# Which engine adds epsilon to the variance in nine layer norms: from GpSimd to VectorE

## Chip, cores and metric

One Trainium2 chip, 8 cores. Each core runs the same program on its own 4 of the 32 batches; nothing is exchanged between cores. The metric is the device time in microseconds of the slowest core, the median of several runs.

## What is computed

Two layers of a gated model with cross-attention on x (32 batches of 128 rows by 128 columns) and a context (32 x 77 x 128). Each layer adds an attention and a feed-forward block to x, and every block begins with a layer norm:

```python
def _layernorm(x, axis=-1, eps=1e-05):
    m = jnp.mean(x, axis=axis, keepdims=True)
    v = jnp.var(x, axis=axis, keepdims=True)
    return (x - m) / jnp.sqrt(v + eps)
...
x = x + jnp.tanh(g_xattn[0]) * _L0_xattn_ref(_layernorm(x, axis=-1), ctx_1024, ...)
x = x + jnp.tanh(g_ffn[0]) * _L0_ffn_ref(_layernorm(x, axis=-1), ...)
x = x + jnp.tanh(g_xattn[1]) * _L1_xattn_ref(_layernorm(x, axis=-1), ctx_1024, ctx_1024, ...)
x = x + jnp.tanh(g_ffn[1]) * _L1_ffn_ref(_layernorm(x, axis=-1), ...)
```

The first attention has 16 heads with rotary angles, the second has one head. The first feed-forward block is a mixture of 8 experts between two sigmoid layers and ends with a layer norm of its own. The second is a mixture of 8 experts with a shared one, each a product of three matrices with sigmoid(h1) * h1 * h2.

## The kernel before, in words

Every engine has a program written out by hand, and they meet through semaphores. A core's 4 batches are taken in two groups of two, except in the first norm, which takes all four. In order of time: the first norm (a0), queries, keys and values, then the first attention in 16 units of 4 heads (to about 38 us); the first feed-forward block for group 0 (norm f, 8 experts numbered 0 to 7, final norm d), the second attention of group 0 (norm a) interleaved with the experts of group 1 (numbers 8 to 15), norm b, and from 73 us the second feed-forward block, 48 chunks of 128 hidden columns (24 for each group). Into the first 24 chunks the rest of group 1 is worked: norms d, a and b.

A norm is a `Norm` object. `vector_moments` (line 116) has VectorE take the statistics of each tile (line 110) and then the mean and variance (line 114, BATCH_NORM_AGGREGATE in the rows). `pool_inverse` (line 122) has GpSimd add epsilon (line 125, TENSOR_SCALAR) and raise to the power -0.5 (line 128, TENSOR_TENSOR with a tile of -0.5). VectorE's `vector_rows` (line 133) then subtracts the mean and multiplies by the inverse; for norm d this is done in two steps, `tail_centre` (line 1014), which needs the mean only, and `tail_add` (line 1023), which needs the inverse and adds to x. TensorE turns the rows (line 139) and ScalarE copies them out (line 144). One semaphore per norm, `steps`, counts 2n + 2 steps: n statistics, n moments, the addition, the power; n is 2, for a0 it is 4. There are nine calls: a0 once, f, d, a and b for two groups each.

What stands behind the moments on VectorE: the rows (a0); the maximum and the shift of attention unit 15 (f, group 0; lines 936 and 942); the first gated product of the experts (f, group 1; line 1000); `tail_centre` (d); `front_input_low(1)` (a, group 0; line 988) and the next product and sum (a, group 1; lines 1115 and 1142); the gated products 10 and 11 (b, group 0; line 1000); a product (b, group 1; line 1115).

What GpSimd does between: the second part of the exponentials in units 0 to 12 (line 595), the low halves of the weights that are split into two parts (`piece_low_`, line 600, each of 768 columns except for the small ones), the zeroing of the selection tiles (lines 630 and 643), two DMAs for them (lines 634 and 650), and the bias additions to x (lines 607 and 614). SP issues nearly all other DMAs and plays no part in the norms.

TensorE's expert n (lines 1470, 1471: hidden layer; 1482: gate spread over the rows, line 1498: out) makes its gate only when VectorE's gated product n - 2 is done, and then the out product of expert n - 2. In the last block TensorE makes two products of three matmuls per chunk (lines 305 to 307); the second of chunk n needs VectorE's product n - 2 (line 1115). The lines 1643 are the down projection.

Of the kernel before, what the change touches and what calls it, by code (L numbers as in the profile page):

```python
# [37 lines left out]
EPS = 1e-5  # L38

ALU = mybir.AluOpType  # L40
# [47 lines left out]
class Norm:  # L88
# [27 lines left out]
    def vector_moments(self, nc, dve, g):  # L116
        for t in range(self.n):
            self.vector_stat(nc, g, t)
        for t in range(self.n):
            self.vector_moment(nc, dve, g, t)  # L120

    def pool_inverse(self, nc, pool, g, exponent):
        v, y = (self.work[:, k, g * self.n:(g + 1) * self.n] for k in (0, 2))
        pool.wait_ge(self.steps.sem, self.steps.upto(g, 2 * self.n))
        nc.gpsimd.tensor_scalar(v, self.mv[:, g * self.n:(g + 1) * self.n, 1], 1.0, EPS, ALU.mult, ALU.add)\
            .then_inc(self.steps.sem, 1)
        pool.wait_ge(self.steps.sem, self.steps.upto(g, 2 * self.n + 1))
        nc.gpsimd.tensor_tensor(y, v, exponent[:, 0:self.n], ALU.pow).then_inc(self.steps.sem, 1)

# [1779 lines left out]
```

## Time and profile before

| | |
|---|---|
| median of 3 runs | 142.36 us (142.29 to 142.41) |
| profiled execution | 142.32 us, span of its slowest core 140.5 us |
| spans of the 8 cores | 139.9 to 140.5 us |
| TensorE, matmuls | 131.0 us busy (93%) |
| VectorE | 104.6 us (74%), 345 instructions |
| ScalarE | 71.6 us (51%), 169 instructions |
| GpSimd | 51.8 us (37%), 63 instructions |
| granted TensorE clock | 0.998 to 1.000 on every core |

The page and the answers below come from one profiled execution, on its slowest core, core 1. Times are microseconds from the span's start unless ns is written. The engines are PE (TensorE's matmuls), PEld (its weight loads, which overlap the matmuls), DVE (VectorE), ACT (ScalarE) and POOL (GpSimd). In a timeline row there stand the start, the time taken, the engine, the line, the operation, what it writes and reads, the shape and how many instructions were merged into the row; in brackets how long the engine was idle before, and what ended that. `ring`, `w1h`, `w2h` are pieces of weights and their high halves.

### The profile page before, as it was taken

How to read it: one execution, taken by the hardware profiler on the slowest of the kernel's cores; microseconds unless marked ns; L12 is line 12 of the kernel's file. 1: busy time of each engine (PE TensorE's matmuls, PEld its weight loads, DVE VectorE, ACT ScalarE, POOL GpSimd, SP SyncE). 2: the span in 40 equal slices, each digit the busy share in tenths (PEclk: the TensorE clock that was granted, in tenths of full speed). 3: DMA queues.
4: the chain of work that ended last, by engine and by line, in shares of the span. 5: the costliest groups of instructions: out<-in, count | busy, mean ns of one | idle time of the engine just before them, and what ended most of it. 6: DMA issues, size and time to landing. Idle time of an engine off the chain costs nothing.

```text
span 140.5 us, 3066 instructions; the slowest of 8 cores (139.9 to 140.5 us)
## 1 busy us (share of the span) xinstructions
PE 131.0 (93%) x1013; PEld 112.5 (80%) x1013; DVE 104.6 (74%) x345; ACT 71.6 (51%) x169; POOL 51.8 (37%) x63
## 2 busy tenths in 40 slices
PE   6986999998998999898999999979999999999992
PEld 2464778887784888545798999979999999999992
DVE  0489999989889761685878798699869757766673
ACT  3053799887765795625855753432333433332330
POOL 8506688688170979622750257200200000000000
PEclk9999999999999999999999999999999999999999
DMA  3768996000024299000000000000000010000001
GB/s 122 169 175 193 269 314 249 0 0 7 0 45 178 69 290 245 26 0 2 5 0 0 0 0 5 0 5 0 5 0 0 5 37 0 0 7 0 0 0 37
DMA packets 4929, 8.64 MB, mean 61 GB/s; under 512 B 655, under 2 KB 2704, under 8 KB 4896
## 3 DMA queue, kind: packets, MB, share of 16 engines
q1 hardware_dynamic: 4690, 8.10, 20.2%
q0 software_dynamic: 80, 0.29, 0.7%
q8 instruction: 8, 0.13, 0.4%
q10 hardware_dynamic: 144, 0.07, 0.2%
q14 instruction: 7, 0.06, 0.1%
HBM read 8.19 MB, written 0.26 MB: 60 GB/s over the span
## 4 chain that ended last, share of the span: by engine, by line
PE 74%; DVE 12%; issue 5%; ACT 4%; POOL 2%; DVEq 0%; POOLq 0%; ACTq 0%
PE bank L1643 14%; PE bank L305 8%; PE bank L306 8%; PE bank L307 8%; PE bank L1342 5%; PE bank L1353 5%; PE bank L1498 5%; PE bank L1364 3%; DVE a_ss L942 2%; DVE a_mx L936 2%; PE bank L1482 2%; PE bank L139 1%; PE bank L1622 1%; PE bank L1523 1%; PE bank L1470 1%
## 5 line engine op out<-in xcount | busy, mean ns | idle before, releaser
L794 ACT ACTIVATE si<-bank 128x256 f32<-128x256 f32 x48 | 18.5, 385 | 32.3 <-PE bank L307 32.3
L1643 PE MATMUL bank<-l_w,gated 128*128 128x128 f32 x192 | 28.6, 274 | 0.0
L1115 DVE TENSOR_TENSOR gated<-bank,si 128x256 f32<-128x256 f32 x48 | 20.1, 419 | 6.9 <-ACT si L794 6.1
L1643 PEld LDWEIGHTS bank<-l_w,gated 128*128 128x128 f32 x192 | 25.1, 190 | 0.0
L305 PE MATMUL bank<-xh,w1l 128*128 128x256 f32 x48 | 17.9, 373 | 0.0
L595 POOL TENSOR_TENSOR a_p<-a_p 77x512 f16<-77x512 f32 x13 | 14.9, 1153 | 3.7 <-ACT a_p L685 3.3
L1342 PE MATMUL bank<-idle 128*128 128x512 bf16 x37 | 12.8, 461 | 1.2 <-DVE idle L1179 1.2
L306 PE MATMUL bank<-xl,w1h 128*128 128x256 f32 x48 | 13.6, 282 | 0.0
L307 PE MATMUL bank<-xh,w1h 128*128 128x256 f32 x48 | 13.5, 281 | 0.0
L307 PE MATMUL bank<-xh,w2h 128*128 128x256 f32 x48 | 13.4, 278 | 0.0
L306 PE MATMUL bank<-xl,w2h 128*128 128x256 f32 x48 | 13.4, 278 | 0.0
L305 PE MATMUL bank<-xh,w2l 128*128 128x256 f32 x48 | 13.4, 278 | 0.0
L1353 PE MATMUL bank<-a_kb,a_qz 128*128 128x308 f32 x32 | 11.7, 452 | 1.3 <-DVE a_qz L1163 1.1
L682 ACT ACTIVATE a_p<-bank 77x512 f32<-77x512 f32 x16 | 9.5, 594 | 2.9 <-PE bank L1364 2.6
L600 POOL TENSOR_TENSOR w1l<-ring,w1h 128x768 fp32r<-128x768 f32 x4 | 7.3, 1832 | 9.5 <-DVE router_parts L289 7.0
L1125 DVE TENSOR_TENSOR gated<-bank,gated 128x256 f32<-128x256 f32 x16 | 6.7, 420 | 5.0 <-PE bank L1622 5.0
L1142 DVE SCALAR_TENSOR_TENSOR x<-bank,l_gx,x 128x128 f32<-128x128 f32 x32 | 9.6, 341 | 1.1 <-PE bank L1643 0.5
L1364 PEld LDWEIGHTS bank<-const,a_ss 128*77 128x77 f32 x64 | 7.9, 147 | 2.7 <-DVE a_ss L942 0.5
L1364 PE MATMUL bank<-const,a_ss 128*77 128x128 f32 x64 | 9.7, 273 | 0.4 <-ACT a_p L685 0.4
L685 ACT ACTIVATE a_p<-bank 77x512 f16<-77x512 f32 x16 | 9.4, 588 | 0.0
L306 PEld LDWEIGHTS bank<-xl,w1h 128*128 128x128 f32 x48 | 9.2, 192 | 0.1
L1498 PE MATMUL bank<-gated,we 128*128 128x256 f32 x32 | 9.3, 384 | 0.0
(215 smaller groups left out, 314.1 us busy)
## 6 DMA issues: line engine op xcount, KB each, us to landing
ring<-in_w SPq DMA_DIRECT2D x8, 384.0 KB, 9.6
l_w<-in_w SPq DMA_DIRECT2D x4, 384.0 KB, 7.9
wf<-in_wf SPq DMA_DIRECT2D x1, 526.5 KB, 4.4
ring<-in_ws SPq DMA_DIRECT2D x2, 256.0 KB, 6.3
we<-in_ws SPq DMA_DIRECT2D x1, 512.0 KB, 7.8
a_wa<-in_wa SPq DMA_DIRECT2D x3, 128.0 KB, 4.1
wl<-in_wl SPq DMA_DIRECT2D x1, 265.0 KB, 4.6
x<-in_x SPq DMA_DIRECT2D x1, 256.0 KB, 3.0
```

The lines of the kernel that those rows point to most:

```text
L305: nc.tensor.matmul(out, w_low, m_high, start=start, stop=False)
L306: nc.tensor.matmul(out, w_high, m_low, start=False, stop=False)
L307: return nc.tensor.matmul(out, w_high, m_high, start=False, stop=stop)
L595: nc.gpsimd.tensor_tensor(p2[:, u % 4, :], p32[:, u % 2, :], p1[:, u % 4, :], ALU.subtract)\
L794: nc.scalar.activation(si[:, n % 2, :], bank_h1[n % 2][:, 0:GT], ACT.Silu).then_inc(si_ready.sem, 1)
L1115: nc.vector.tensor_tensor(out, bank_h2[n % 2][:, 0:GT], si[:, n % 2, :], ALU.mult)\
L1142: nc.vector.scalar_tensor_tensor(out=x[:, b, :], in0=sum_at(k, t), scalar=tg[:, 3:4] if e is None else gx[:, g, t, e:e + 1], in1=x[:, b, : ...
L1342: nc.tensor.matmul(bank[:, :], idle[:, 0:128], idle[:, :], start=True, stop=True)
L1353: nc.tensor.matmul(bank_s[u % 2][:, 0:NQ * S].rearrange("t (j s) -> t j s", j=NQ), qz[:, c, b * T:(b + 1) * T], kb[:, :, b, :], start=True ...
L1364: last = nc.tensor.transpose(bank_t[u % 2][0:S, j * T:(j + 1) * T], ss[:, u % 3, j, :], ident)
L1498: nc.tensor.matmul(bank_y[:, 0:GT], we2[:, e * 2 * M0:(e + 1) * 2 * M0], hp[:, n % 3, :], start=False, stop=e == E0 - 1).then_inc(y_made.s ...
L1643: made = nc.tensor.matmul(sum_at(k, t), ag[:, n % 4, t * T:(t + 1) * T], w3[:, c * 128:(c + 1) * 128], start=first and (final or t == 0), ...
```

## The change

VectorE adds epsilon behind its moments, with a wait for the last moment of the same norm; GpSimd waits for that step and does the power. The count of steps stays.

```diff
@@ -118,12 +118,13 @@
             self.vector_stat(nc, g, t)
         for t in range(self.n):
             self.vector_moment(nc, dve, g, t)
+        v = self.work[:, 0, g * self.n:(g + 1) * self.n]
+        dve.wait_ge(self.steps.sem, self.steps.upto(g, 2 * self.n))
+        nc.vector.tensor_scalar(v, self.mv[:, g * self.n:(g + 1) * self.n, 1], 1.0, EPS, ALU.mult, ALU.add)\
+            .then_inc(self.steps.sem, 1)
 
     def pool_inverse(self, nc, pool, g, exponent):
         v, y = (self.work[:, k, g * self.n:(g + 1) * self.n] for k in (0, 2))
-        pool.wait_ge(self.steps.sem, self.steps.upto(g, 2 * self.n))
-        nc.gpsimd.tensor_scalar(v, self.mv[:, g * self.n:(g + 1) * self.n, 1], 1.0, EPS, ALU.mult, ALU.add)\
-            .then_inc(self.steps.sem, 1)
         pool.wait_ge(self.steps.sem, self.steps.upto(g, 2 * self.n + 1))
         nc.gpsimd.tensor_tensor(y, v, exponent[:, 0:self.n], ALU.pow).then_inc(self.steps.sem, 1)
```

## Rows read from the trace of the kernel before

**Rows 1.** The page: the chain that ended last, by engine

```profile
PE 74%; DVE 12%; issue 5%; ACT 4%; POOL 2%; DVEq 0%; POOLq 0%; ACTq 0%
```

**Rows 2.** Groups by line: the additions of norm b (mean ns)

```profile
L125 POOL TENSOR_SCALAR b_norm_work<-b_norm_mv 128x2 f32<-128x2 f32 x2 | 0.4, 191 | 9.4 <-DVE b_norm_mv L114 9.3
```

**Rows 3.** Timeline, VectorE: dependent small steps of the router

```profile
63.54 0.17 DVE L275 RECIPROCAL router_tot<-router_tot 128x2 f32<-128x2 f32 x1
...
63.74 0.18 DVE L281 TENSOR_TENSOR router_d<-router_em,router_tot 128x16 f32<-128x16 f32 x1
```

**Rows 4.** Timeline, 60.1 to 60.9 us: VectorE and GpSimd at once

```profile
60.12 0.42 DVE L988 TENSOR_TENSOR cs<-c,cs 64x256 fp32r<-64x256 f32 x1
60.25 0.35 POOL L125 TENSOR_SCALAR a_norm_work<-a_norm_mv 128x2 f32<-128x2 f32 x1 [1.55 <-DVE a_norm_mv L114]
...
60.69 0.69 POOL L128 TENSOR_TENSOR a_norm_work<-a_norm_work,exponent 128x2 f32<-128x2 f32 x1
...
60.87 0.28 DVE L227 TENSOR_TENSOR router_eq<-router_lg 128x128 f32<-128x128 f32 x1
```

**Rows 5.** Groups by line, VectorE: 154 columns by two operations (mean ns)

```profile
L1063 DVE TENSOR_TENSOR l_ex<-l_ex 128x154 f32<-128x154 f32 x2 | 0.6, 320 | 0.1
...
L1051 DVE TENSOR_SCALAR l_ss<-l_ex 128x154 f32<-128x154 f32 x1 | 0.2, 229 | 0.0
```

**Rows 6.** Timeline around norm f, group 0

```profile
33.41 1.15 POOL L595 TENSOR_TENSOR a_p<-a_p 77x512 f16<-77x512 f32 x1 [0.39 <-ACT a_p L685]
...
33.94 0.30 DVE L114 BATCH_NORM_AGGREGATE f_norm_mv<-f_norm_stats 128x2 f32<-128x6 f32 x2
...
34.16 0.45 DVE L936 TENSOR_REDUCE a_mx<-bank 128x4 f32<-128x308 f32 x1
...
35.30 0.43 PEld L1364 LDWEIGHTS bank<-const,a_ss 128*77 128x77 f32 x4 [0.45 <-DVE a_ss L942]
...
35.68 0.60 DVE L133 TENSOR_SCALAR f_xn<-x,f_norm_mv,f_norm_work 128x128 f32<-128x128 f32 x2 [0.56 <-POOL f_norm_work L128]
```

**Rows 7.** Timeline around norm f, group 1

```profile
46.38 0.30 DVE L114 BATCH_NORM_AGGREGATE f_norm_mv<-f_norm_stats 128x2 f32<-128x6 f32 x2
46.60 1.84 POOL L600 TENSOR_TENSOR w1l<-ring,w1h 128x768 fp32r<-128x768 f32 x1
46.67 0.79 DVE L1000 TENSOR_TENSOR gated<-bank,si 128x256 f32<-128x256 f32 x2
...
47.16 0.19 PEld L1482 LDWEIGHTS bank<-gt,sel 128*128 128x128 f32 x1
```

**Rows 8.** Timeline around norm d, group 0

```profile
55.82 1.82 POOL L600 TENSOR_TENSOR w2l<-ring,w2h 128x768 fp32r<-128x768 f32 x1
...
57.12 0.25 DVE L114 BATCH_NORM_AGGREGATE d_norm_mv<-d_norm_stats 128x2 f32<-128x6 f32 x2
...
58.74 0.62 DVE L1023 SCALAR_TENSOR_TENSOR x<-dn,d_norm_work,x 128x128 f32<-128x128 f32 x2 [0.73 <-POOL d_norm_work L128]
```

**Rows 9.** Timeline around norm b, group 0

```profile
67.53 1.83 POOL L600 TENSOR_TENSOR w1l<-ring,w1h 128x768 fp32r<-128x768 f32 x1 [2.52 <-DVE tot L1077]
...
68.85 0.30 DVE L114 BATCH_NORM_AGGREGATE b_norm_mv<-b_norm_stats 128x2 f32<-128x6 f32 x2
...
69.07 0.75 DVE L1000 TENSOR_TENSOR gated<-bank,si 128x256 f32<-128x256 f32 x2
...
69.55 0.39 PE L1482 MATMUL bank<-gt,sel 128*128 128x256 f32 x1 [0.22 <-DVE gated L1000]
```

**Rows 10.** Timeline around norm d, group 1

```profile
79.98 1.83 POOL L600 TENSOR_TENSOR w1l<-ring,w1h 128x768 fp32r<-128x768 f32 x1 [7.01 <-DVE router_parts L289]
...
80.55 0.30 DVE L114 BATCH_NORM_AGGREGATE d_norm_mv<-d_norm_stats 128x2 f32<-128x6 f32 x2
...
81.37 0.41 DVE L1115 TENSOR_TENSOR gated<-bank,si 128x256 f32<-128x256 f32 x1
...
82.57 0.19 PEld L305 LDWEIGHTS bank<-xh,w2l 128*128 128x128 f32 x1
```

## The prediction

> **What bounds the kernel now.** I read the chain that ended last first. TensorE carries 74% of it, VectorE 12%, GpSimd 2% [rows 1], so a VectorE instruction costs time where TensorE waits for what stands behind it, and the GpSimd addition was worth something only where its result ended a wait. Then I read the additions themselves, nine executions of line 125, and the timeline of every engine around each of the nine norms: who ended VectorE's wait for the inverse, what VectorE does directly behind the moments, and what GpSimd is doing when the moments are ready.
>
> **The parts of the change.** Removed from GpSimd: nine additions of 128x2 (one of 128x4), 192 ns by their spans [rows 2]. What counts on a chain is start to start, 0.27 us, as the power cannot start before the addition is done. Added to VectorE: nine additions, each with a wait for the moment just in front of it. The nearest rows are the dependent steps of the router: the reciprocal of 128x2 starts at 63.54, what reads it at 63.74 [rows 3], 0.20 us for a dependent pair. I take 0.20 us of VectorE per norm where nothing else holds it. Below, it could be the bare slot of such a small instruction, about 0.1 us (two moments that don't wait for each other take 0.25 to 0.30 us together [rows 6, 8]), if the wait lies in the shadow of something else; above, see the next part. GpSimd's power keeps a wait, for the same count, now posted by VectorE. No DMA and no queue of SP's is moved.
>
> **Does a GpSimd instruction hold the new addition?** The trace shows the two engines holding each other once. VectorE's difference at 60.12 reads two SBUF tiles until 60.54; GpSimd's addition, begun at 60.25, ends at 60.60, 0.35 us instead of 0.19, just behind it [rows 2, 4]. The other direction is not shown: no VectorE instruction of this kernel that would use the second path runs under a long GpSimd instruction. Under GpSimd's power (60.69 to 61.38) a two-input comparison of VectorE starts at 60.87 and is done in 0.28 us [rows 4], so it is not held; but the power reads two columns only, where the low halves of the weights read 768 [rows 7]. And an immediate tensor_scalar does use a second path here: over 154 columns it takes 0.23 us, a tensor_tensor of the same width 0.32 [rows 5], so about two elements per cycle. So the hold is bounded by nothing (below) and by the rest of the running GpSimd instruction (above). I take nearly the upper end, because the one row that shows the two engines meeting shows the later one waiting for the earlier one's end.
>
> The Trainium skill states this as a rule (SBUF — State Buffer, section Who interferes with whom): of a VectorE instruction in a two-port mode and a GpSimd instruction, the one that issues first keeps the shared pair for its whole length and the other fully blocks. Its page VectorE: DVE Perf Modes, section What auto-detection actually checks, puts an instruction with one source and destination in SBUF and even counts into such a mode, which is what the new additions are. It speaks against this change; by it the time is the sum below, without it the sum of the first rival. The trace agrees in the direction that it shows (0.35 us against 0.19), and the power's row does not show it in the other.
>
> **The sum, norm by norm.** GpSimd is idle at the first norm of all, at both norms a and at the second norm b, so only the 0.20 us counts there, of which more below. In five places it is in the middle of a long instruction.
>
> - Norm f, group 0: moments end at 34.24, GpSimd's subtraction at 34.56 [rows 6]. The new addition is held 0.32 us, and the row maximum behind it (34.16) starts some 0.5 us later, so TensorE's transposes of unit 15 (weights at 35.30, released by ScalarE with about 0.1 us to spare) start 0.4 later. The power starts where it did, f_xn at 35.68 as before, and TensorE's turn of it is pushed by 0.2. ScalarE's last exponentials stand behind that turn. Term +0.2.
> - Norm f, group 1: moments end at 46.68; GpSimd began a split of 768 columns at 46.60 that ends at 48.44 [rows 7]. Hold 1.76 plus 0.20. Directly behind stands the first gated product of the experts (46.67), for which TensorE's gate of expert 2 waits: weights at 47.16, the product done at 47.09, 0.07 us to spare. From there to the end of the experts TensorE has no gap to give back, and GpSimd's own queue (bias, splits) waits for rows that VectorE makes behind product 4. Term +1.9.
> - Norm d, group 0, and norm a, group 0: moments end at 57.37, GpSimd's split at 57.64 [rows 8]. Hold 0.27, then the addition: what GpSimd no longer does itself it now waits for, so the power and the residual at 58.74 stay where they are. Norm a then adds its 0.20 with GpSimd idle, in front of the difference at 60.12 [rows 4], for which the second group's experts wait, and ahead of the rows of a. Term +0.2.
> - Norm b, group 0: moments end at 69.15, the split at 69.36 [rows 9]. Hold 0.21 plus 0.20; behind it product 10 (69.07), for which TensorE already waits, idle 0.22 us until 69.55. Term +0.4 at the most; the rows of b (wait for the power) come no later. I take +0.35.
> - Norm d, group 1, and norm a, group 1: moments end at 80.85, the split that began at 79.98 at 81.81 [rows 10]. Hold 0.96 plus 0.20, so the product at 81.37 ends at 82.95 instead of 81.79; TensorE needs it at 82.57. That is 0.4 at once, and VectorE, 1.16 us late, has two more sums, two more norm steps and the rows of a to catch up. Between 0.4 and 1.16; I take +0.8.
> - The first norm (its rows are not what TensorE waits for, the key weights are) and norm b, group 1 (the product behind it is asked for a chunk later): nothing. If these covers are gone they cost 0.20 each.
>
> Sum 0.2 + 1.9 + 0.2 + 0.35 + 0.8 = 3.45 us. The profiled execution took 142.32 us (span 140.5), the median of the runs is 142.36: 0.04 above. 142.32 + 3.45 = 145.8; as a hold may end some tenths before the GpSimd instruction's written end, I say 145.7. Late next would be TensorE on VectorE's products in the experts, at the place of the 1.9.
>
> **Rivals.** (1) No hold: two columns are too few, or the paths don't meet. Then the power starts earlier where GpSimd was busy, and VectorE is 0.20 later behind each moment. Norm f, group 0: the rows gain up to 0.27, TensorE's turn, which now waits for the second row, 0.15 of it. Norm f, group 1: ScalarE's result, not VectorE, releases the first product, so +0.12. Norms d and a, group 0: -0.25 from the residual's wait of 0.73 [rows 8], +0.20 from norm a: -0.05. Norm b, group 0: +0.15, on TensorE's wait for product 10. Norms d and a, group 1: the product's margin of 0.8 us (81.79 to 82.57 [rows 10]) covers it, the rows of a later +0.1. Sum +0.17: 142.5 us. For it: the power's row. Against: the held addition.
> (2) Faster: the new addition costs VectorE no more than its slot of 0.1 us, in the shadow of waits that are there anyway, and both places where VectorE waits for the power (35.68, 0.56 us idle; 58.74, 0.73 us idle [rows 6, 8]) gain 0.27 in full. 0.54 less 0.1 in norms a and b each: -0.34, 142.0 us. It decides if TensorE's wait at 69.55 and the product at 46.67 don't move by more than 0.1 each. Little speaks for it, since the addition reads what the moment wrote last and so can't slip under it.
> (3) The hold exists but only the long one matters: norm f, group 1 alone, 144.2 us. This is inside the likeliest case's own range.
>
> **How the numbers follow.** Hold: 0.60, predicted 145.7, its own range 144.0 to 146.6 (only the long hold and little else, to full holds with VectorE's delay of 1.16 at norm d passed on whole, and 0.5 for order changes). No hold: 0.33. Faster: 0.07. A measurement of this kernel can tell about 0.2%, 0.28 us. Of rival 1's 0.33 two thirds lie within that. So faster 0.07, same 0.22, slower 0.71. The range reaches down through the first rival, 142.1, and up to 146.6.
>
> **What would show it.** In the profile after: the new VectorE addition with a mean far over 0.2 us, or an idle gap in front of it that ends with GpSimd's instruction; in norm f, group 1, near 48.4 us; a TensorE gap of nearly 2 us in front of the third expert's gate. Without the hold: all nine additions near 0.17 us within 0.1 us behind the moments, powers 0.25 us earlier behind busy GpSimd stretches, and the first product of the experts 0.1 to 0.2 us later. The prediction is wrong if the product that starts at 46.67 now starts before 47.2 then.

## The result, and the profile after

The changed kernel takes 145.74 us (median of 6 runs, 144.69 to 146.45) beside 142.38 us for the kernel before on the same chips; the ratio is 1.0233, with a 95% interval of 1.0212 to 1.0253. The time forecast was 145.7. Runs in which the cores of one die show a far lower clock throughout (157 to 159 us; they occur with the kernel before as well) are left out of every figure here. The profiled execution took 145.94 us, its slowest core (core 2) 144.1 us. Section 4 of its page, beside [rows 1], shows where the chain went: from TensorE to VectorE.

```profile
PE 69%; DVE 17%; issue 5%; ACT 4%; DMA 2%; POOL 1%; DVEq 0%; ACTq 0%; POOLq 0%
```

The groups by line of VectorE (core 2) hold the added instruction, now line 123 (number, busy us, mean ns, idle before):

```profile
L123 DVE TENSOR_SCALAR f_norm_work<-f_norm_mv 128x2 f32<-128x2 f32 x2 | 2.0, 1024 | 0.1
...
L123 DVE TENSOR_SCALAR d_norm_work<-d_norm_mv 128x2 f32<-128x2 f32 x2 | 1.1, 564 | 0.1
...
L123 DVE TENSOR_SCALAR b_norm_work<-b_norm_mv 128x2 f32<-128x2 f32 x2 | 0.4, 188 | 0.1
...
L123 DVE TENSOR_SCALAR a_norm_work<-a_norm_mv 128x2 f32<-128x2 f32 x2 | 0.3, 170 | 0.1
```

All write two columns, and at both norms a, where GpSimd is idle, they take 170 ns. At norms f and d the means are 1024 and 564: a duration that grows without more work is a wait inside the instruction, called a hold below. The timeline of core 1, whose clock stayed at 1.00, shows for what. These rows answer to [rows 7] (norm f, group 1):

```profile
46.14 0.30 DVE L114 BATCH_NORM_AGGREGATE f_norm_mv<-f_norm_stats 128x2 f32<-128x6 f32 x2
46.36 1.81 POOL L601 TENSOR_TENSOR w1l<-ring,w1h 128x768 fp32r<-128x768 f32 x1
...
46.47 1.73 DVE L123 TENSOR_SCALAR f_norm_work<-f_norm_mv 128x2 f32<-128x2 f32 x1
...
48.11 0.74 DVE L1001 TENSOR_TENSOR gated<-bank,si 128x256 f32<-128x256 f32 x2
...
48.58 0.39 PE L1483 MATMUL bank<-gt,sel 128*128 128x256 f32 x1 [1.38 <-DVE gated L1001]
```

GpSimd's split began 0.11 us ahead of the addition, and the addition ends with it (48.20 and 48.17). TensorE stands still for 1.38 us. At norm d, group 1 (core 2, answering to [rows 10]) the addition behaves in the same way, 0.96 us and an end 0.02 behind GpSimd's:

```profile
82.92 1.84 POOL L601 TENSOR_TENSOR w1l<-ring,w1h 128x768 fp32r<-128x768 f32 x1 [7.41 <-DVE router_parts L290]
```

```profile
83.82 0.96 DVE L123 TENSOR_SCALAR d_norm_work<-d_norm_mv 128x2 f32<-128x2 f32 x1
```

There is a second loss that the sum did not have. After TensorE's gap the granted clock of some cores falls to its lower level, 1.2 GHz in place of 2.4, for about 3.4 us; this is called a fall below. The windows query for 49.0 to 52.5 us, first core 1, then core 2 (busy us and number of each engine, then the granted clock, DMA share and GB/s):

```profile
49.00:52.50 3.50, 3.50 (x23) 3.24 (x22) 2.07 (x6) 2.92 (x7) 0.67 (x2) 1.00 1.00 243
```

```profile
49.00:52.50 3.50, 3.50 (x14) 3.03 (x13) 1.26 (x4) 1.82 (x4) 0.54 (x1) 0.52 0.91 278
```

TensorE did 23 matmuls in the one and 14 in the other, in the same time. In the six runs the clock fell on 0 to 4 of the 8 cores (mean clock 0.988 over their span), on two in most; their spans are 1.2 to 2.3 us longer than the median of the others. The one run without a fall is the fastest, 144.69. As the metric is the slowest core, one core is enough.

How far each stage is late I read from the starts of the same instructions, counted from TensorE's first score matmul of the core, because the cores begin some tenths of a microsecond apart. The table has the kernel before, the changed one and e5_reduce on core 1, and e10_d1_only on core 2; the cores at full clock of one run agree within 0.12 us in every line:

```
us from the first score matmul         before   changed   diff    reduce   d1 only
turn of norm f's rows, group 0          25.13     25.29   +0.16    25.15    25.14
low half of the experts' input, grp 0   34.18     34.17   -0.01    34.03    34.19
turn of norm f's rows, group 1          42.02     43.66   +1.64    41.97    42.03
statistics of norm b, group 0           57.49     58.94   +1.45    57.11    57.50
first up matmul of the last block       62.24     63.85   +1.61    62.02    62.26
turn of norm a's rows, group 1          75.03     77.25   +2.22    74.69    75.60
end of VectorE's last sum              127.53    129.74   +2.21   127.50   128.09
```

So without a fall of the clock the change costs 2.2 us: 1.64 at norm f, group 1, -0.19 from there to norm b (norms d and a, group 0), +0.16 at norm b, +0.61 at norms d and a, group 1. The rest, up to 145.74, is the clock.

### The profile page after: what moved, and what is told of

Same layout as the page of the kernel before. It is cut to its first block, busy times and chain, and to the rows that moved or that the text cites. A ratio compares the mean times of both kernels' runs of the same rounds, so it can differ in the third digit from the quotient of the medians.

```text
span 144.1 us, 3062 instructions; the slowest of 8 cores (142.3 to 144.1 us)
## 1 busy us (share of the span) xinstructions
PE 131.8 (91%) x1009; PEld 113.4 (79%) x1013; DVE 108.0 (75%) x354; ACT 71.7 (50%) x169; POOL 50.2 (35%) x54
## 4 chain that ended last, share of the span: by engine, by line
PE 69%; DVE 17%; issue 5%; ACT 4%; DMA 2%; POOL 1%; DVEq 0%; ACTq 0%; POOLq 0%
PE bank L1644 13%; PE bank L306 8%; PE bank L307 7%; PE bank L308 7%; PE bank L1499 5%; PE bank L1354 4%; PE bank L1365 3%; DMA x<-in_x 2%; DVE a_ss L943 2%; DVE a_mx L937 2%; PE bank L1343 2%; PE bank L1483 2%; PE bank L1379 1%; PE bank L1419 1%; PE bank L1623 1%
## 5 line engine op out<-in xcount | busy, mean ns | idle before, releaser
L1116 DVE TENSOR_TENSOR gated<-bank,si 128x256 f32<-128x256 f32 x48 | 20.2, 421 | 7.1 <-ACT si L795 6.3
L1343 PE MATMUL bank<-idle 128*128 128x512 bf16 x33 | 10.9, 443 | 1.3 <-DVE idle L1180 1.2
L1499 PE MATMUL bank<-gated,we 128*128 128x256 f32 x32 | 10.4, 419 | 0.0
L1001 DVE TENSOR_TENSOR gated<-bank,si 128x256 f32<-128x256 f32 x16 | 6.6, 420 | 4.9 <-ACT si L732 4.0
L732 ACT ACTIVATE si<-bank,wf 128x256 f32<-128x256 f32 x16 | 7.3, 472 | 5.6 <-PE bank L1472 3.1
```

The costliest lines, as they stand in the source:

```text
L1116: nc.vector.tensor_tensor(out, bank_h2[n % 2][:, 0:GT], si[:, n % 2, :], ALU.mult)\
L1343: nc.tensor.matmul(bank[:, :], idle[:, 0:128], idle[:, :], start=True, stop=True)
L1499: nc.tensor.matmul(bank_y[:, 0:GT], we2[:, e * 2 * M0:(e + 1) * 2 * M0], hp[:, n % 3, :], start=False, stop=e == E0 - 1).then_inc(y_made.s ...
```

## The experiments

The theory, H: a VectorE tensor_scalar on SBUF (the memory in which the tiles lie that both engines read here) waits inside itself for the end of a GpSimd instruction that is running on SBUF; TensorE then stands still long enough for some cores' clock to fall. The rivals: any small instruction at that place stalls (R), and the loss is made elsewhere, in the last block (R2).

**e1_pointer: epsilon as a pointer scalar, all nine places.**

```diff
-        nc.vector.tensor_scalar(v, self.mv[:, g * self.n:(g + 1) * self.n, 1], 1.0, EPS, ALU.mult, ALU.add)\
+        nc.vector.tensor_scalar(v, self.mv[:, g * self.n:(g + 1) * self.n, 1], self.eps[:, 0:1], None, ALU.add)\
...
```

VectorE fills the tile `eps` once at the start, here and in the next experiment.

> As the changed kernel, but epsilon comes as a pointer scalar from a tile, a form that the trace of before shows at one element per cycle (the multiplication by the mask, 308 columns in 0.38 us). Theory H, the hold: a VectorE instruction that reads one SBUF tile two elements at a time can't start beside a running GpSimd instruction that reads SBUF; this form can. Then all nine additions take 0.17 to 0.25 us, also the one at norm f, group 1, TensorE has no gap near 47 us, no core's clock falls, and the time is 142.3 to 142.8 us. Rival R: the place in VectorE's program costs (any small instruction there that reads what the moment wrote): the additions near 46.5 and 84 us stay at 1.7 and 0.96 us, and the time at 145.7.

Measured: 146.50 us, ratio 1.0286 (1.0263 to 1.0308). The additions at norm f, group 1, and norm d, group 1, stay at 1737 and 958 ns; where GpSimd is idle they take 228. My expectation missed, and one reason was a wrong reading. The mask multiplication (308 columns in 380 ns) against 228 ns for two columns gives 152 ns for 306 columns, 0.50 ns a column; a tensor_tensor, with 320 ns for 154 columns [rows 5] and 160 for two (the next run), takes 1.05. So the pointer form too works on two columns at a time. A pointer is no way out. Taken alone, this run would fit rival R.

**e2_two_inputs: epsilon by a tensor_tensor with a second SBUF tile.**

```diff
-        nc.vector.tensor_scalar(v, self.mv[:, g * self.n:(g + 1) * self.n, 1], 1.0, EPS, ALU.mult, ALU.add)\
+        nc.vector.tensor_tensor(v, self.mv[:, g * self.n:(g + 1) * self.n, 1], self.eps[:, 0:self.n], ALU.add)\
...
```

> As the changed kernel, but epsilon is added by a tensor_tensor with a second SBUF tile, one element per cycle. Theory H with the second path used by any two SBUF inputs as well: the holds stay, 1.7 and 0.96 us, the clock falls on some cores, 145.2 to 146.2 us. Rival: only the two-at-a-time mode meets GpSimd: additions of 0.17 us, 142.3 to 142.8 us. Rival R (the place): 145.7 too, so this run tells only together with the pointer form.

Measured: 146.16 us, 1.0261 (1.0246 to 1.0277), held as foreseen; 1733 ns at norm f, group 1, 945 at norm d, group 1, 160 where GpSimd is idle. A form with two SBUF inputs is held as well. This run does not tell H from R either.

**e5_reduce: the same sum by a tensor_reduce.** Epsilon is preset in a third column of the moments' tile, and VectorE reduces the pair.

```diff
-        self.mv = sb(f"{name}_mv", [128, groups * n, 2])
+        self.mv = sb(f"{name}_mv", [128, groups * n, 3])
...
-        nc.vector.tensor_scalar(v, self.mv[:, g * self.n:(g + 1) * self.n, 1], 1.0, EPS, ALU.mult, ALU.add)\
+        nc.vector.tensor_reduce(v, self.mv[:, g * self.n:(g + 1) * self.n, 1:3], AX.X, ALU.add)\
...
```

> Epsilon stands preset in a third column beside mean and variance, and VectorE adds it by a tensor_reduce over the pair (variance, epsilon), at the same nine places, behind the same wait; in the trace no VectorE instruction with one SBUF input other than tensor_scalar was stretched beside GpSimd (statistics and moments ran beside its subtractions in 0.28 and 0.17 us). Theory H: not held anywhere, 0.17 to 0.2 us each, TensorE has no gap near 47 us, clock 1.0, 142.2 to 142.7 us (the sum of the prediction's first rival was +0.17). Rival R (a small instruction behind the moment's own result is what stalls): 1.7 and 0.96 us again, 145.7 us.

Measured: 142.31 us, ratio 0.9990 (0.9979 to 1.0000). Same place, same wait for the moment, same result, and the groups by line show no hold at any norm:

```profile
L127 DVE TENSOR_REDUCE b_norm_work<-b_norm_mv 128x2 f32<-128x4 f32 x2 | 0.3, 158 | 0.1
L127 DVE TENSOR_REDUCE f_norm_work<-f_norm_mv 128x2 f32<-128x4 f32 x2 | 0.3, 158 | 0.1
L127 DVE TENSOR_REDUCE a_norm_work<-a_norm_mv 128x2 f32<-128x4 f32 x2 | 0.3, 157 | 0.1
L127 DVE TENSOR_REDUCE d_norm_work<-d_norm_mv 128x2 f32<-128x4 f32 x2 | 0.3, 156 | 0.1
```

Rival R falls: by the table the place costs 0.1 us at norm f, group 1 (from the low half of the experts' input to the turn it takes 7.94 us in place of 7.84), and the form of the instruction 3.4 us in all (145.74 less 142.31). The timeline at norm f, group 1 (core 1):

```profile
46.64 0.16 DVE L127 TENSOR_REDUCE f_norm_work<-f_norm_mv 128x2 f32<-128x4 f32 x1
46.72 0.75 DVE L1007 TENSOR_TENSOR gated<-bank,si 128x256 f32<-128x256 f32 x2
```

The product starts 0.08 us after the addition. The Trainium skill says of tensor_reduce that on trn2 it never contends with GpSimd (SBUF — State Buffer, section Who interferes with whom); the 156 to 158 ns beside GpSimd's splits agree.

**e6_halves: GpSimd's split at norm f, group 1, as two instructions of 384 columns.**

```diff
+                    if i == small:
+                        half_piece = (PIECES[i][2] - PIECES[i][1]) // 2
+                        nc.gpsimd.tensor_tensor(piece(low_of, i)[:, 0:half_piece], came(i)[:, 0:half_piece],
+                                                piece(high_of, i).bitcast(F32)[:, 0:half_piece], ALU.subtract)\
...
+                        nc.gpsimd.tensor_tensor(piece(low_of, i)[:, half_piece:], came(i)[:, half_piece:],
+                                                piece(high_of, i).bitcast(F32)[:, half_piece:], ALU.subtract)\
...
```

> As the changed kernel, but GpSimd's first split of 768 columns, the one that runs when norm f, group 1, has its moments, is made by two instructions of 384 columns. Theory H, hold to the end of the instruction that is running: 0.85 to 0.95 us instead of 1.73, TensorE's gap near 0.5 us, no clock falls, 143.7 to 144.1 us. Rival: VectorE gets in only when GpSimd has no instruction waiting: 1.7 us or more again, 145.7.

Measured: 143.79 us, 1.0096 (1.0082 to 1.0110), and the clock fell on no core. The hold follows the length of the instruction that runs, not the queue behind it: the addition ends with the first half, 47.68 and 47.66, though the second already waits (GpSimd, then VectorE, core 3).

```profile
46.65 1.01 POOL L604 TENSOR_TENSOR w1l<-ring,w1h 128x384 fp32r<-128x384 f32 x1
47.61 1.01 POOL L607 TENSOR_TENSOR w1l<-ring,w1h 128x384 fp32r<-128x384 f32 x1
```

```profile
46.75 0.93 DVE L123 TENSOR_SCALAR f_norm_work<-f_norm_mv 128x2 f32<-128x2 f32 x1
47.60 0.74 DVE L1013 TENSOR_TENSOR gated<-bank,si 128x256 f32<-128x256 f32 x2
```

**e3_f1_on_gpsimd and e7_late_f1: the long hold taken out in two ways.** In the first, GpSimd adds epsilon at norm f, group 1, as before, and VectorE at the other eight. In the second VectorE does it there too, but behind the product of expert 3. The edit of the first:

```diff
+BY_VECTOR = ('a00', 'f0', 'd0', 'd1', 'a0', 'a1', 'b0', 'b1')
...
+        if self.name[:-5] + str(g) not in BY_VECTOR:
+            return
...
```

And of the second:

```diff
-                    f_norm.vector_moments(nc, dve, g)
+                    f_norm.vector_moments(nc, dve, g, g == 0)
...
+                    if e == 3:
+                        f_norm.vector_add(nc, dve, 1)
```

> As the changed kernel, but for norm f, group 1, alone GpSimd adds epsilon as before. Theory H: the long hold of 1.73 us and the fall of the clock behind it go (-1.6 and about -1.1 us), the hold of 0.96 us at norm d, group 1, stays: 142.9 to 143.3 us, clock 1.0 on every core. Rival R2 (the time is lost in the last block, on VectorE's backlog there): 144.5 us or more, clocks still falling.

> As the changed kernel, but at norm f, group 1, the addition stands behind the gated product of expert 3 instead of behind the moments; by then (about 49.2 us) GpSimd has ended its split. The power's result is not asked for before the product of expert 4. Theory H: this addition 0.17 to 0.25 us, the hold of 0.96 at norm d, group 1, stays, clock 1.0: 142.8 to 143.1 us, as with GpSimd's addition there (142.85). Rival R2, that GpSimd's DMA or power behind the split holds it as well: 0.5 us or more at this addition, above 143.3 us.

Measured: 142.85 us, 1.0031 (1.0021 to 1.0042), and 142.93 us, 1.0037 (1.0023 to 1.0050), with no fall of the clock in either; the late addition takes 159 ns at 49.4 us, while GpSimd is idle. The first lies 0.05 us under the range expected. Both are 2.8 to 2.9 us below the changed kernel, more than the 1.64 of the hold's delay: the clock's part goes with it. The two expectations call different things R2, and both fall: the loss is not made in the last block, and GpSimd's DMA or power behind the split does not hold the late addition.

**e9_f1_only and e10_d1_only: one place alone moved to VectorE.** The kernel before with `BY_VECTOR = ('f1',)` and `('d1',)`.

> The kernel before, with only norm f, group 1, changed to VectorE's tensor_scalar. Theory H: hold 1.7 us, TensorE 1.6 us later, plus a clock that falls on some cores (up to 1.6 us more on those): 144.0 us in a run without a fall, 145.0 to 145.6 in most. Rival, that the loss needs the other holds as well: under 143.5 us.

> The kernel before, with only norm d, group 1, changed to VectorE's tensor_scalar. Theory H: hold 0.95 us, TensorE 0.5 to 0.6 us later by the turn of norm a's rows, no fall: 142.9 to 143.1 us. Rival (VectorE catches up in the last block, where TensorE is the bound): 142.4 us.

Measured: 144.92 us, 1.0164 (1.0136 to 1.0193), runs from 143.93, where the clock fell on no core, to 145.20; and 142.87 us, 1.0034 (1.0021 to 1.0047). The three runs of the first that have a fall take 144.75 to 145.20, somewhat less than the 145.0 to 145.6 expected, and the second lies 0.03 us under its range. In the table above norm d, group 1, alone makes the turn of norm a's rows 0.57 us later (0.51 to 0.57 over the eight cores), and all of it stays to the end (0.50 to 0.58). By the same starts norm f, group 1, alone is 1.6 to 1.7 us late at the end, in the run without a fall. Together the two places make up the 2.2 us.

**e4_warm: work for TensorE in the gap.** The hold stays, six matmuls on the idle tile fill TensorE's wait.

```diff
                     hidden(e)
+                    if e == 2:
+                        keep_warm(bank_c, 6)
                     spread_gate0(e)
```

> As the changed kernel, with six matmuls on the idle tile (1.3 us) between the hidden layer of expert 2 and its gate, where TensorE stood still 1.4 us. Theory H with the clock: the hold stays at 1.73 us, but no core's clock falls: every run at 144.5 to 144.9 us instead of 144.7 to 146.5. Rival: the falls come from somewhere else: spread and median as in the changed kernel, 145.7 us, clocks of 0.988 on some cores.

Measured: 144.66 us, 1.0158 (1.0141 to 1.0175), runs from 144.57 to 144.72 in place of 144.69 to 146.45. The addition is still held (1.73 us), and the gate's matmul comes as late as before (core 1):

```profile
46.97 1.47 PE L1343 MATMUL bank<-idle 128*128 128x512 bf16 x6
48.51 0.39 PE L1483 MATMUL bank<-gt,sel 128*128 128x256 f32 x1
```

In these four runs the clock fell on none of 32 cores, in the six of the changed kernel on 12 of 48. So the falls come from TensorE's 1.4 us without work, and they carry 1.1 us of the median.

**e8_reduce_some: the best that the experiments point to.** VectorE adds by tensor_reduce at the first norm, at norm f, group 0, and at norms d and a; GpSimd keeps its own addition where VectorE's products stand right behind the moments, at norm f, group 1, and norms b.

> The addition by tensor_reduce on VectorE where it gained up to the last block (the first norm, norm f group 0, norms d, norm a), GpSimd's own addition at norm f group 1 and at norms b, where VectorE's products stand right behind the moments. If the additions' cost at norm b, group 0 (about 0.16 us between b's statistics and the last block) was real and the gain before it (0.38 us) stays: 141.9 to 142.2 us, against 142.31 with all nine. Rival: TensorE's own row in the last block takes it back, as the all-nine form lost its 0.3 us there: 142.3 us, no difference.

Measured: 142.10 us, ratio 0.9986 (0.9976 to 0.9997). It is faster than the kernel before by 0.14%, an interval that only just leaves out 1, and faster than the changed kernel by over 3 us. By the starts, it enters the last block 0.49 us ahead of the kernel before and ends 0.24 ahead. The lead is still 0.61 us at the turn of norm a's rows, group 1, and shrinks behind it though TensorE's gaps there add up to the same 0.8 us as in the kernel before; what takes it back is open.

## Why the prediction was right, and where it was not

The mechanism was right: the addition is held to the end of the GpSimd instruction that runs (1.73 us at norm f, group 1, predicted 1.76; 0.96 at norm d, group 1, predicted 0.96; 0.31 at norm f, group 0, predicted 0.32). The time of 145.7 was not right by its own steps, and that the number came out is luck. The terms add up to 3.45 us, the cores at full clock lost 2.2, and the clock, which had no term, made the sum whole. Two errors cancelled.

One step was too large in all five places: the sum put the addition's own 0.20 us on top of each hold. On every core of the changed kernel the held additions end 0.02 to 0.03 us behind GpSimd's instruction, so their own work is done within the hold. Term by term:

- Norm f, group 0, +0.2: measured 0.16 at the turn and nothing behind it. The step "the power starts where it did, f_xn at 35.68 as before" failed: the rows began 0.27 us earlier against the first score matmul, since the power began at once behind the hold, and VectorE's parts of the exponentials began as much earlier. Unit 15's transposes came 0.23 us later and not 0.4.
- Norm f, group 1, +1.9: 1.64. The product starts 1.67 us later against the core's first score matmul, because it begins 0.09 us ahead of the addition's written end (48.11 and 48.20), so the addition's own 0.20 us is not paid. TensorE lost nearly all of the 1.67.
- Norms d and a, group 0, +0.2: -0.19. The step by which the power and the residual "stay where they are" failed. GpSimd's power, whose input is already there, starts 0.11 us behind the split (59.03), where its own addition put 0.35 us between; the residual came 0.27 us earlier after the statistics (core 1, beside [rows 8]):

```profile
59.14 0.71 POOL L129 TENSOR_TENSOR d_norm_work<-d_norm_work,exponent 128x2 f32<-128x2 f32 x1
59.88 0.61 DVE L1024 SCALAR_TENSOR_TENSOR x<-dn,d_norm_work,x 128x128 f32<-128x128 f32 x2 [0.31 <-POOL d_norm_work L129]
```

- Norm a, group 0, in the same term: its own 0.20 is paid in front of VectorE's difference, which begins 0.54 us behind the start of the moments in place of 0.33, but not in front of norm a's rows, which begin 2.17 us after the start of the statistics in place of 2.13. The addition that [rows 4] show stretched to 0.35 us on GpSimd is gone from the chain, and the power starts 0.64 us behind the moments' start in place of 0.90.
- Norm b, group 0, +0.35: 0.16. The hold there was 0.04 us (202 to 215 ns on most cores in place of 170); with tensor_reduce, which is not held, the same place costs 0.16 too. So the term was that of a small instruction at this place and not of a hold.
- Norms d and a, group 1, +0.8: 0.61, of which norm d alone makes 0.51 to 0.57.
- The missing term is the granted clock. The text named "a TensorE gap of nearly 2 us" and did not ask what the clock does after one. It is worth about 1.1 us of the median, as the filled gap shows.
- The first rival, no hold, has now its own measurement: with tensor_reduce it is -0.1 us and not +0.17, because the gain at norms d and a, group 0, is larger (0.33 us by norm b's statistics, predicted 0.05).
- The rule of the Trainium skill (SBUF — State Buffer, section Who interferes with whom) agrees with every form of the addition that was tried beside GpSimd's splits: tensor_scalar with an immediate and with a pointer, and tensor_tensor with two SBUF inputs (1.73 to 1.74 us each). Beside GpSimd's power it does not agree, and there the measurement decides: VectorE's comparison in [rows 4] has two SBUF inputs, began 0.18 us after the power, and took 0.28 us, as its three other executions did. The other way round the power was lengthened: in the changed kernel it starts 0.11 us behind VectorE's difference at norm a, group 0 (61.47, 0.42 us), and takes 0.86 us in place of the 0.69 of [rows 4].

```profile
61.58 0.86 POOL L129 TENSOR_TENSOR a_norm_work<-a_norm_work,exponent 128x2 f32<-128x2 f32 x1 [1.73 <-DVE a_norm_work L123]
```

That the forms which are held share a second path to SBUF is the explanation that fits; the runs show which forms wait and for what, not the path.

## What to carry to other kernels

Before a small VectorE instruction is put in, look at what GpSimd is doing at that moment, not at the instruction's 0.17 us: beside GpSimd's tensor_tensor of 384 to 768 columns, tensor_scalar and two-input forms on SBUF lasted until GpSimd's instruction ended, and everything behind them on VectorE waited along. If the place can't be moved, change the form (a tensor_reduce over a preset column did the same sum in 0.16 us), or cut GpSimd's instruction into shorter ones (two halves took the hold from 1.73 to 0.93 us). And when a new wait makes TensorE stand still for as long as the 1.4 us here, look at the granted clock of all cores and not only at the gap: here the clock took half as much again.

## What was not expected of the hardware

A gap of 1.38 us in TensorE's work, behind 46 us in which it was busy for 41, was followed by 3.4 us at the lower clock on some cores and by none on others of the same run, and which cores they were changed from run to run (0 to 4 of 8); what decides it is open. The gap of 0.57 us of e6_halves and TensorE's other waits of up to 0.8 us in the kernel before were followed by no fall on any core. A pointer scalar makes a two-column tensor_scalar longer (228 ns for 170) but does not take it off the path that GpSimd holds.
